# Weight scaling moved from VectorE to GpSimd, and softmax sums of nearly all units moved from TensorE to VectorE

### What does this kernel compute?

```
xn  = layernorm(x)                                   # x: 4 x 2048 x 4096
q   = xn @ Wq  (32 heads of 128);  k, v = xn @ Wkv   # one key/value head
p   = softmax(causal(q k^T / sqrt(128) + slope[h] * (pos_k - pos_q)))
out = x + (p v) @ Wo + xn @ ((w_q - 128) * scales)^T  # scales: one per 32 inputs
```

### What was edited?

The quantised panels are scaled by GpSimd, in a subtraction and a multiplication over the whole panel, after it has issued the load of the panel two places on. Units 0 to 62 are summed by VectorE. It now also adds the lower 64 partitions of the sum to the upper 64 (`fold`), and puts the high part into partitions 0 to 63 and the low part into 64 to 127 of one buffer, so that one matmul sums both. The order of the fill panels alternates the two kinds, the closing steps of a unit come two tiles later, a tile's weighted sum is one matmul over all its columns, and ScalarE touches its Sqrt and Exp functions ahead of their first use.

```diff
-VECTOR_SUMS = (16, 63)
+VECTOR_SUMS = (0, 63)
...
-            vector += 0.06 + 0.135 * blocks + 1.8 / length
+            vector += 0.06 + 0.135 * blocks + 2.5 / length
...
-        if n_f == 32 or (q_left and due):
+        if n_f == 32 or (q_left and (due or (i + 1) % 2 == 0 or n_f > n_q + 1)):
...
         def gpsimd_program(e):
+            def dequant(n):
+                ob = PANELS[n][1]
+                e.wait_ge(*ring_landed(n))
+                e.wait_ge(sem[f"sc{ob % 3}"], (ob // 3 + 1) * 16)
+                w = panel(n).rearrange("p (t c) -> p t c", c=128)
+                s = bass.AP(scl, ob % 3 * 128, [[3 * 128, 128], [0, 32], [1, 128]])
+
+                e.tensor_scalar(w, w, 128.0, None, ALU.subtract).then_inc(sem["dif"], 1)
+                e.wait_ge(sem["dif"], ob + 1)
+                e.tensor_tensor(w, w, s, ALU.mult).then_inc(sem["deq"], 1)
...
                 e.dma_start(out=panel(n), in_=panel_source(n)).then_inc(ring_landed(n)[0], 16)
+
+                if n >= 6 and PANELS[n - 2][0] == "f":
+                    dequant(n - 2)
...
             def split(u):
-                e.wait_ge(sem["merge"], n_summed[u] + 1)
-                if n_summed[u] >= 1:
-                    e.wait_ge(sem["usum"], n_summed[u])
-                e.tensor_copy(acc_hl[:, 0:512], acc[:, 0:512]).then_inc(sem["high"], 1)
-                e.wait_ge(sem["high"], n_summed[u] + 1)
-                e.tensor_tensor(acc_hl[:, 512:1024], acc[:, 0:512], acc_hl[:, 0:512],
+                k = n_summed[u] + 1
+                e.wait_ge(sem["merge"], k)
+                e.tensor_tensor(acc[0:64, 0:512], acc[0:64, 0:512], acc[64:128, 0:512], ALU.add).then_inc(sem["fold"], 1)
+                e.wait_ge(sem["fold"], k)
+                if k >= 2:
+                    e.wait_ge(sem["usum"], k - 1)
+                e.tensor_copy(acc_hl[0:64, :], acc[0:64, 0:512]).then_inc(sem["high"], 1)
+                e.wait_ge(sem["high"], k)
+                e.tensor_tensor(acc_hl[64:128, :], acc[0:64, 0:512], acc_hl[0:64, :],
                                 ALU.subtract).then_inc(sem["low"], 1)
...
-            def dequant(ob, part):
...
-                e.scalar_tensor_tensor(w, w, 128.0, s, ALU.subtract, ALU.mult).then_inc(sem["deq"], 1)
...
-                        elif after in (6, 7):
+                        elif after in (8, 9):
...
-                        elif after == 8:
+                        elif after == 10:
                             normalize(u)
...
-            for T in range(NTILES + LAG + 6):
+            for T in range(NTILES + 11):
...
-                for ob, part in dequant_parts(T):
-                    dequant(ob, part)
...
+            e.activation(table[:], eps[:], AF.Sqrt)
             root(0)
...
                     if g == 3 and t + 1 < NT:
                         root(t + 1)
+                    elif g == 0 and t == NT - 1:
+                        e.activation(table[:], eps[:], AF.Exp)
...
-                            e.wait_ge(sem["deq"], 4 * (i + 1))
+                            e.wait_ge(sem["deq"], i + 1)
...
-                    for i, (lo, hi) in enumerate(t["runs"]):
-                        ins = e.matmul(ps[:, b * 512 + lo * 128:b * 512 + hi * 128], lhsT,
-                                       expb[:, T % ESLOTS * 512 + lo * 128:T % ESLOTS * 512 + hi * 128],
-                                       start=(first and i == 0), stop=(last and i == len(t["runs"]) - 1))
+                    lo, hi = t["lo"] * 128, t["hi"] * 128
+                    ins = e.matmul(ps[:, b * 512 + lo:b * 512 + hi], lhsT,
+                                   expb[:, T % ESLOTS * 512 + lo:T % ESLOTS * 512 + hi],
+                                   start=first, stop=last, skip_group_check=True)
...
-                for i in range(2):
-                    ins = e.matmul(ps_sum[:, b * 512:(b + 1) * 512], ones[:], acc_hl[:, i * 512:(i + 1) * 512],
-                                   start=(i == 0), stop=(i == 1))
+                ins = e.matmul(ps_sum[:, b * 512:(b + 1) * 512], ones[:], acc_hl[:], start=True, stop=True)
...
-                    if summed_by_vector(unit["u"]) and T == unit["last"] + 5:
+                    if summed_by_vector(unit["u"]) and T == unit["last"] + 7:
```

More of the change, by code:

```diff
@@ L207 @@
         "ones", "eps", "bn", "std", "rcp", "xn", "xtr", "xev", "kvmm", "kvev", "vtr", "vtev",
-        "q0mm", "q0ev", "fill", "qev", "fev", "smm", "exp", "mask", "acc", "merge", "high", "low", "usum", "av", "rec", "norm", "deq", "omm",
+        "q0mm", "q0ev", "fill", "qev", "fev", "smm", "exp", "mask", "acc", "merge", "fold", "high", "low", "usum", "av", "rec", "norm", "dif", "deq", "omm",
         "oev")
@@ L254, in build_nc @@
         eps = en1(nc.sbuf_tensor("eps_s", [128, 1], F32))
+        table = en1(nc.sbuf_tensor("table_s", [128, 1], F32))
         psA_tr = en1(nc.psum_tensor("psA_tr", [128, 2048], BF16))
@@ L267, in build_nc @@
         acc = en2(nc.sbuf_tensor("acc", [128, 2 * 512], F32))
-        acc_hl = en2(nc.sbuf_tensor("acc_hl", [128, 2 * 512], BF16))
+        acc_hl = en2(nc.sbuf_tensor("acc_hl", [128, 512], BF16))
         xtf = en2(nc.sbuf_tensor("xtf", [128, 2 * 512], F32))
@@ L360, in chunks_before @@
             return sum(FILL[k // 2][0] == kind for k in range(n))
[L362 to L371, removed]
         n_added = {t["T"]: k for k, t in enumerate(t for t in TILES if summed_by_vector(t["u"]))}
@@ L404, in sync_program @@
                 if c == 1 and ob + 3 < 32:
-                    e.wait_ge(sem["deq"], 4 * (ob + 1))
+                    e.wait_ge(sem["deq"], ob + 1)
                     e.dma_start(out=scl[:, ob % 3 * 128:(ob % 3 + 1) * 128],
@@ L597, in finish_units @@
                             split(u)
-                        elif after in (6, 7):
-                            reciprocal_part(u, 2 * (after - 6))
-                            reciprocal_part(u, 2 * (after - 6) + 1)
-                        elif after == 8:
+                        elif after in (8, 9):
+                            reciprocal_part(u, 2 * (after - 8))
+                            reciprocal_part(u, 2 * (after - 8) + 1)
+                        elif after == 10:
                             normalize(u)
@@ L606, in finish_units @@
                         normalize(u)
-            for T in range(-8, 0):
-                for ob, part in dequant_parts(T):
-                    dequant(ob, part)
             e.wait_ge(sem["masks"], 16)
-            for T in range(NTILES + LAG + 6):
+            for T in range(NTILES + 11):
                 if T < NTILES and TILES[T]["diag"] is not None:
@@ L851, in unit_sum @@
                 e.wait_ge(sem["low"], n_summed[u] + 1)
-                e.wait_ge(sem["norm"], u - 1)
-                for i in range(2):
-                    ins = e.matmul(ps_sum[:, b * 512:(b + 1) * 512], ones[:], acc_hl[:, i * 512:(i + 1) * 512],
-                                   start=(i == 0), stop=(i == 1))
+                if u >= 2:
+                    e.wait_ge(sem["norm"], u - 1)
+                ins = e.matmul(ps_sum[:, b * 512:(b + 1) * 512], ones[:], acc_hl[:], start=True, stop=True)
                 ins.then_inc(sem["usum"], 1)
```

### What did one profiled run look like?

The page is one execution under the profiler, slowest core; times in us unless marked ns, Lnnn a source line. Parts: engine busy times, 40 slices in busy tenths (PEclk is TensorE's granted clock), DMA queues, the critical chain, the costliest instruction groups (busy, mean ns, idle before and its releaser), DMA issues.

```text
span 1720.8 us, 29429 instructions; the slowest of 8 cores (1715.5 to 1720.8 us)
## 1 busy us (share of the span) xinstructions
PE 1659.7 (96%) x9051; PEld 847.8 (49%) x9051; DVE 975.3 (57%) x1757; ACT 496.5 (29%) x961; POOL 55.1 (3%) x105
## 2 busy tenths in 40 slices
PE   2798999999999999999999999999999999999999
PEld 2657755554444444444444444444444444444444
DVE  6856465667778777877877778787840000000100
ACT  2424445533333333333333333333320000000000
POOL 0000000000000000000000000000000000000000
PEclk9899999999999999999999999999999999999999
DMA  9996552344444443544444353434446776766651
GB/s 270 281 217 202 90 122 51 60 97 94 103 89 88 104 98 88 104 98 96 106 87 103 81 121 76 100 88 105 93 101 149 152 153 151 157 165 150 147 128 68
DMA packets 51414, 207.90 MB, mean 121 GB/s; under 512 B 5952, under 2 KB 10048, under 8 KB 34752
## 3 DMA queue, kind: packets, MB, share of 16 engines
q0 software_dynamic: 14256, 102.83, 35.5%
q1 hardware_dynamic: 37008, 103.18, 17.1%
HBM read 275.26 MB, written 33.55 MB: 179 GB/s over the span
## 4 chain that ended last, share of the span: by engine, by line
PE 92%; DMA 3%; DVE 3%; issue 1%; ACT 1%; DVEq 0%; SPq 0%; ACTq 0%
PE ps_q L808 46%; PE ps_o L886 26%; PE ps_sc L824 5%; PE ps_av L843 5%; DMA xblk<-x 3%; PE ps_q L760 2%; PE psA_k L747 2%; PE psA_v L747 2%; PE ps_sum L854 1%; PE psA_tr L729 1%; PE ps_sum L843 1%; DVE recb L556 1%; DVE lnst L471 0%; DVE xn_tm L490 0%; DVE ring_s L578 0%
## 5 line engine op out<-in xcount | busy, mean ns | idle before, releaser
L808 PE MATMUL ps_q<-xnt,ring_s 128*128 128x512 bf16 x3840 | 944.2, 379 | 0.0
L712 ACT ACTIVATE expb<-ps_sc,bias_s 128x128 bf16<-128x128 f32 (+3 forms) x787 | 386.0, 502 | 638.6 <-PE ps_sc L824 530.1
L808 PEld LDWEIGHTS ps_q<-xnt,ring_s 128*128 128x128 bf16 x3840 | 368.3, 98 | 361.1 <-issue 1.5
L886 PE MATMUL ps_o<-qat,ring_s 128*128 128x512 bf16 x2048 | 442.2, 379 | 0.0
L886 PEld LDWEIGHTS ps_o<-qat,ring_s 128*128 128x128 bf16 x2048 | 200.3, 98 | 241.5
L633 DVE TENSOR_TENSOR outst<-ps_o,xt_s 128x512 f32<-128x512 f32 x64 | 41.2, 686 | 397.7 <-PE ps_o L886 397.7
L556 DVE RECIPROCAL recb<-ps_sum 128x128 f32<-128x128 f32 x256 | 227.1, 925 | 24.8 <-PE ps_sum L854 23.7
L530 DVE TENSOR_TENSOR acc<-acc,expb 128x256 f32<-128x256 f32 (+3 forms) x451 | 212.2, 484 | 11.7 <-ACT expb L712 2.7
L824 PE MATMUL ps_sc<-qat,kt 128*128 128x128 bf16 (+3 forms) x700 | 211.6, 302 | 0.8 <-ACT vt L649 0.8
L843 PE MATMUL ps_av<-expb,vt 128*128 128x512 bf16 (+3 forms) x756 | 211.3, 292 | 0.0
L568 DVE TENSOR_TENSOR expb<-expb,masks_s 128x128 bf16<-128x128 bf16 x256 | 56.4, 220 | 216.8 <-ACT expb L712 215.8
(11 more groups left out here) (48 smaller groups left out, 530.9 us busy)
## 6 DMA issues: line engine op xcount, KB each, us to landing
xblk<-x SPq DMA_DIRECT2D x32, 1024.0 KB, 13.3
ring_s<-wqi POOLq DMA_DIRECT2D x32, 1024.0 KB, 9.9
ring_s<-wo POOLq DMA_DIRECT2D x32, 1024.0 KB, 11.5
ring_s<-wq POOLq DMA_DIRECT2D x31, 1024.0 KB, 10.2
xtf<-xt SPq DMA_DIRECT2D x64, 256.0 KB, 5.2
part<-fst SPq DMA_DIRECT2D x64, 256.0 KB, 4.8
xt_s<-part SPq DMA_DIRECT2D x32, 512.0 KB, 12.2
out<-outst SPq DMA_DIRECT2D x32, 512.0 KB, 11.4
```

Source lines behind the costliest of these rows:

```text
L712: ins = e.activation(expb[:, T % ESLOTS * 512 + a * 128:T % ESLOTS * 512 + b * 128], ps_sc[:, T % 2 * 512 + a * 128:T % 2 * 512 + b * 128] ...
L808: ins = e.matmul(ps_q[:, c * 512:(c + 1) * 512], panel(k)[:, dt * 128:(dt + 1) * 128], xnt[:, dt * 1024 + c * 512:dt * 1024 + (c + 1) * 51 ...
L886: ins = e.matmul(ps_o[:, p0 + c * 512:p0 + (c + 1) * 512], panel(n)[:, h * 128:(h + 1) * 128], qat[:, h * 1024 + c * 512:h * 1024 + (c + 1 ...
```

### How fast was the old version?

| what | value |
|---|---|
| time, median of 3 | 1721.66 us (1721.56 to 1721.97) |
| profiled execution, its own time | 1722.33 us |
| its span, slowest core | 1720.8 us (cores 1715.5 to 1720.8) |
| mean granted TensorE clock of the cores | 0.989 to 0.996 |
| PE, DVE, ACT, POOL busy | 1659.7, 975.3, 496.5, 55.1 us |
| stage two | about 211 to 1274 us from the span's start |

### What happened to the run time?

Run time went up by 27.2%.

| | before | after |
|---|---|---|
| time, median of 4 | 1721.61 us | 2210.61 us (2175.65 to 2227.81) |
| time, undisturbed executions | 1719.32 to 1721.97 us | 2175.65 and 2203.44 us |
| ratio, undisturbed executions | | 1.272 (1.2657 to 1.2783), slower |
| core shown: span, granted clock | 1720.8 us, 0.994 | 2165.5 us, 0.892 |
| stage two, by TensorE's scores to its first `ps_o` | 211.0 to 1274.4 us | 210.4 to 1719.1 us |

The change costs 27%, and all of it lies in stage two: that stage is 445 us longer, and the spans shown differ by 445. In some executions, of the kernel before as well, the cores of one die ran longer at a lower granted clock, so the times compared from here on are of the other, undisturbed ones, and of the profiled one of the change core 3 is read, whose 2165.5 us is close to the fastest.

What follows compares the result with a forecast made beforehand. TensorE was taken to bound the kernel: 11.0 us of ones-pass columns and 6.7 us of closing matmuls, together 17.7 us, come off the 1721.61 us before, giving 1704 us, range 1698 to 1716, with 0.82 for faster.

Steps and rivals of the forecast that it cites:

- What bounds the kernel: TensorE: Attention stage: TensorE, busy throughout each 200 us stretch with about 4 us of waits, sets the time; VectorE busy 157 of 200.
- TensorE saves 17.7 us of columns: Attention stage: 26,112 columns of ones passes go, 11.0 us, and closing matmuls fall from 94 to 63, 6.7 us.
- VectorE gets 45 us lighter, and nobody makes TensorE wait: Attention stage: VectorE loses 155 us of scaling, gains about 37 accumulation, 30 casts, merges and splits, 43 folds; TensorE keeps its gain.
- GpSimd needs 10 to 15 us for a panel: Scaling of 32 panels: two to three times VectorE's 4.9 us each, 320 to 480 us of GpSimd work in 1,060.
- The strongest way to the other side: GpSimd's passes and VectorE's two-input operations block each other: VectorE's stage 720 + 420 us, kernel about 1,790 us; slower 0.13.

### Why was the prediction wrong?

The prediction held that TensorE would stay the limit and VectorE would get lighter, and gave 1704 us; the kernel took 2175.65 and 2203.44 us. The main cause: while an instruction of GpSimd works on SBUF, VectorE's casts stand still until it ends. So do VectorE's operations that read two inputs from SBUF if GpSimd reads there too, beside the subtraction until 1.2 to 1.6 us before its end. With whole-panel passes of 10.6 and 8.0 us, 32 times, VectorE stood still for 534 of GpSimd's 595 us, its stage grew from 741 us of own work to 1275, and TensorE, which needs a mask product, a normalised unit or a split sum from it every few microseconds, waited for 338 us and ran 126 us longer for a lower clock. With the scaling alone put back on VectorE the kernel took 1708.6 and 1709.1 us. With GpSimd filling the panels in place of scaling them, so that it writes and reads nothing, the two-input operations took their usual time (0.67 us for a 128x512 addition), the casts alone were held up, and the kernel took 1830.4 us.

Point by point:

- *What bounds the kernel: TensorE.* Right for the kernel before (busy 1060 of 1063.5 us, 4.0 us of waits), and right for all of the change but the scaling.
- *TensorE saves 17.7 us of columns.* Right in kind: with the scaling left on VectorE the stage came out 12.5 us shorter and the kernel 11 us faster. Waits of TensorE grew from 4.0 to 8.2 us, which covers most of the difference.
- *VectorE gets 45 us lighter, and nobody makes TensorE wait.* This is the step that failed. The addition itself was sound: with the scaling left on VectorE the new work came to 92 us in stage two, where the prediction had 110. But it took each duration from the rows of before, where GpSimd was busy for 6 of 200 us, and put the wait for GpSimd at nothing; it measured 534 us on VectorE. Those rows cannot show what the durations are beside a busy GpSimd: the 128x512 addition went from 0.67 to 1.7 us on the mean, the cast of that size from 0.43 to 1.7.
- *GpSimd needs 10 to 15 us for a panel.* It took 18.6 us. That was harmless for its own deadline, as TensorE never waited for a panel in this kernel, but it is 595 us of hold-up where the prediction counted 320 to 480.
- *The strongest way to the other side.* The mechanism was named, two passes at the same memory holding each other up, with a chance of 0.13. Its size was off: 720 + 420 = 1140 us of VectorE against 1275 measured, and a time of 1790 us against 2176 and more. With the two sizes as measured the same sum is 741 + 595 = 1336 us, above the 1275. Even so the stage took 1510 us. The sum of two busy times was taken for its length, which leaves out that TensorE takes its operands from VectorE in order, so that a standstill of 10 us is a wait on TensorE and not only lost slack on VectorE, and that TensorE's clock fell to 1.2 GHz in the wait of 10.6 us that was looked at and stayed there for the first matmuls behind it.

GpSimd's total did not decide by itself. Cut into pieces of 512 columns it was busy for longer, 749 us, and the kernel took 1756.9 and 1755.6 us; in halves of a panel it took 2087 us. VectorE gets one or two operations through to each GpSimd instruction, and its standstill fell with the number of instructions, from 534 us (64) over 470 (128) to 249 (512); that the one follows from the other is argued from these three and the order of the instructions, and not shown apart. Seven tiles of lag and eleven buffers in place of three and eight, with the long passes kept, gave 2156.6 us in one execution, no clear gain: the waits moved from the mask products to the closing steps of the units.

The Trainium skill, page "SBUF — State Buffer", section "SBUF: two separate sides", has this rule of an exclusive lock. By its words the second to start waits for the whole instruction of the first. The casts that ended 0.3 us after GpSimd's 10.55 us pass agree; the operations with two inputs that ended 1.2 to 1.6 us before such a pass did not wait for the whole of it.

Left open: how the 107 us that the rest of the change costs on top of GpSimd's scaling (2068.95 us with the scaling alone moved) divide between the sums, the fold and the later closing; and how much of a hold-up a pipeline deepened on every path would hide.

### What carries over to other kernels?

Before work is moved from VectorE to GpSimd, list VectorE's operations by where their inputs lie. Those with two SBUF inputs stood still here beside GpSimd instructions that read SBUF, the casts between SBUF tiles beside any long one, those that read PSUM beside none. Where the first two kinds are frequent, GpSimd's busy time is added to VectorE's, not taken off it: here moving 155 us of VectorE work made 595 us of GpSimd work and 534 us of standstill. If it must be moved, cut it into instructions about as long as VectorE's own (pieces of 1.2 to 1.7 us took the loss from 27% to 2%), and price a stall of an engine that feeds TensorE with the clock that TensorE loses in it.

### What did the runs show of the hardware that was not expected?

- Two SBUF inputs against a write-only GpSimd instruction: no hold-up (64x512 splits at 684 to 689 ns for all 63, beside 566 us of fills). Casts from bf16 to float32 in SBUF are held up even then, to 4.2 us beside fills of 3.5 us.
- An operation with two SBUF inputs was free again 1.2 to 1.6 us before GpSimd's 10.55 us subtraction ended (20 of 20), a cast only 0.08 to 0.29 us after its end (11 of 11).
- The hold-up seems to go both ways, and weakly. GpSimd's subtraction took 10.55 us for 4096 columns and 5.38 for 2048 (medians), so by a straight line about 1.50 us for 512, an estimate; it took 1.66, and up to 2.00. The multiplication, 7.97 and 4.09 us, took its 1.16 us. By the same line more than half of the step from 595 to 749 us of GpSimd's busy time is a fixed part of about 0.2 us to each instruction.
- On GpSimd the pass with one tensor input was the slower: 10.56 us for subtracting a constant from 4096 bf16 columns, 8.02 us for multiplying them by a float32 tensor. VectorE did both at once in 4.9 us, in four quarters.
- TensorE's granted clock stood at 1.00 over a wait of 3.03 us and fell to 0.50 (1.2 GHz) in the wait of 10.58 us that followed. It was still at 0.50 when the next matmuls began, at 1155.43 us, and at 1.00 again from 1159. With waits of at most 3.5 us (the kernel with pieces of 512 columns) stage two kept 0.99.
